# First layer's output tiles turned by an identity, halves added by VectorE

### What does this kernel compute?

```python
def _L0_gnn_ref(x1, x2, v, adj):
    q = x1.reshape(n, HEAD_SIZE, -1).transpose(1, 0, 2) * SCALE
    k = x2.reshape(n, HEAD_SIZE, -1).transpose(1, 0, 2)
    vv = v.reshape(n, HEAD_SIZE, -1).transpose(1, 0, 2)
    scores = jnp.einsum('hnd,hmd->hnm', q, k)
    scores = jnp.where(adj > 0, scores, NEG_FILL)
    attn = jax.nn.softmax(scores, axis=-1)
    out = jnp.einsum('hnm,hmd->hnd', attn, vv)
    return out.transpose(1, 0, 2).reshape(n, -1)

h = jnp.maximum(_layernorm(x, axis=-1), 0.0)
x = x + _L0_gnn_ref(h, L0_gnn_x2, L0_gnn_v, adj)
# the second layer follows, with additive attention over the same adj
```

### What does the change do?

The matmul that turned the output tile and added its two halves at once (moving operand: two 64-wide identities above each other) is replaced by a plain transpose with the 128-wide identity. The transposed tile goes to the PSUM columns in which the unit's output was summed up. VectorE then adds the two halves to the residual one after the other, each scaled, in four operations in place of two, with a semaphore between the first two and the last two. The second layer keeps the old form.

```diff
--- before.py
+++ after.py
@@ -349,7 +349,7 @@
             mm.then_inc(s["tf"], 1)
 
 
-def attend0(nc, x, x1, v_sb, mask, early, early_loads, adj, keys, values, q_dram, mask_dram, ident, stacks, sem):
+def attend0(nc, x, x1, v_sb, mask, early, early_loads, adj, keys, values, q_dram, mask_dram, ident, stack4_sb, sem):
 
 
 
@@ -359,7 +359,7 @@
     STEPS, FLIP_STEPS = BLK, NB // 2
     W = UNITS
     UP = 2 * GROUPS
-    stack2, stack4 = stacks
+    stack4 = stack4_sb
     with ExitStack() as ctx:
         sb = lambda n, shape, dt: ctx.enter_context(nc.sbuf_tensor("b_" + n, shape, dt))
         z = sb("z", [P, 2, G8, QTR], F32)
@@ -379,7 +379,7 @@
         o_ps = ctx.enter_context(nc.psum_tensor("b_o_ps", [P, 2, 512], F32))
         s = {n: sem("b_" + n) for n in (
             "scores", "masked", "top", "max", "exp", "flipped", "turned", "evac", "pv", "o_copied", "den", "o_turned",
-            "sums", "added", "conv", "passed_pe", "passed_dve", "passed_pool")}
+            "sums", "half", "added", "conv", "passed_pe", "passed_dve", "passed_pool")}
         q_in = [sem(f"b_q_in{i}") for i in range(2)]
         key_in = [sem(f"b_key_in{i}") for i in range(2)]
         v_in = [sem(f"b_v_in{i}") for i in range(2)]
@@ -660,9 +660,8 @@
                 sl = (u.j + du) % 2
                 pe.wait_ge(s["o_copied"], u.at(1, du + 1))
                 for sub in range(SUB):
-                    mm = pe.matmul(o_ps[:, sl, 256 + DH * sub:256 + DH * sub + DH],
-                                   o_sb[:, sl, sub * P:(sub + 1) * P], stack2[:], start=True, stop=True,
-                                   skip_group_check=True)
+                    mm = pe.transpose(o_ps[:, sl, sub * P:(sub + 1) * P], o_sb[:, sl, sub * P:(sub + 1) * P],
+                                      ident[0][:])
                 mm.then_inc(s["o_turned"], 1)
 
             def body(u):
@@ -750,11 +749,16 @@
                 nc.vector.reciprocal(rinv[:, sl], o_ps[:, sl, 384:384 + SUB]).then_inc(s["sums"], 1)
                 dve.wait_ge(s["sums"], u.at(1, du + 1))
                 dve.wait_ge(res_in[parity], u.loop * 4 + 16 * ((u.j + du) // 4 + 1))
-                for sub in range(SUB):
-                    r = res[:, parity, sub, DH * sl:DH * sl + DH]
-                    ins = nc.vector.scalar_tensor_tensor(
-                        out=r, in0=o_ps[:, sl, 256 + DH * sub:256 + DH * sub + DH], scalar=rinv[:, sl, sub:sub + 1],
-                        in1=r, op0=ALU.mult, op1=ALU.add)
+                for e in range(2):
+                    if e:
+                        dve.wait_ge(s["half"], u.at(2, 2 * du + 2))
+                    for sub in range(SUB):
+                        r = res[:, parity, sub, DH * sl:DH * sl + DH]
+                        ins = nc.vector.scalar_tensor_tensor(
+                            out=r, in0=o_ps[:, sl, P * sub + DH * e:P * sub + DH * e + DH],
+                            scalar=rinv[:, sl, sub:sub + 1], in1=r, op0=ALU.mult, op1=ALU.add)
+                        if e == 0:
+                            ins.then_inc(s["half"], 1)
                 ins.then_inc(s["added"], 1)
 
             def body(u):
@@ -1206,7 +1210,7 @@
                     sp.dma_start(mask_rows[:, t, :], mask_dram[t]).then_inc(mask_in[t], 16)
 
             attend0(nc, x, x1_dram, v_sb, mask, early, early_loads, adj, keys, values, q_dram, mask_dram, idp,
-                    (stack2, stack4), sem)
+                    stack4, sem)
             prepare1(nc, x1_dram, early, early_in, w_sb, w_in, a, v1_dram, v_sb, f1_dram, part_dram, f2, idp, sem,
                      first_masks)
         attend1(nc, x1_dram, out, v1_dram, v_sb, mask_rows, mask_in, mask_dram, idp, stack2, sem, f1_dram, part_dram,
```

### Where does the old version spend its time?

The page is one execution under the profiler, slowest core; times in us unless marked ns, Lnnn a source line. Parts: engine busy times, 40 slices in busy tenths (PEclk is TensorE's granted clock), DMA queues, the critical chain, the costliest instruction groups (busy, mean ns, idle before and its releaser), DMA issues. The chain is left out here.

```text
span 4882.6 us, 140298 instructions
## 1 busy us (share of the span) xinstructions
PE 4719.6 (97%) x46594; PEld 2730.8 (56%) x46594; DVE 4620.8 (95%) x5400; ACT 3709.3 (76%) x5774; POOL 1247.2 (26%) x5134
## 2 busy tenths in 40 slices
PE   6999999999999999999897999999999999999999
PEld 3444444444444444444444666666666666666666
DVE  8999999999999999999788999999999999999998
ACT  4555566666666666666536999999999999999998
POOL 2555555555555555555300000000000000000000
PEclk9999999999999999999998999999999999999999
DMA  8555552232432334323232111322123111232120
GB/s 320 184 168 168 170 149 68 68 83 65 114 70 68 83 73 105 71 67 83 77 127 112 67 69 58 136 77 77 58 76 137 63 72 58 75 138 77 58 74 27
DMA packets 257482, 474.78 MB, mean 97 GB/s; under 512 B 52064, under 2 KB 150880, under 8 KB 232848
## 3 DMA queue, kind: packets, MB, share of 16 engines
q1 hardware_dynamic: 257424, 474.07, 31.3%
HBM read 406.42 MB, written 67.57 MB: 97 GB/s over the span
## 5 line engine op out<-in xcount | busy, mean ns | idle before, releaser
L779 ACT ACTIVATE b_z<-b_z,b_nm 128x1024 f32<-128x1024 f32 x1024 | 1168.9, 1142 | 689.3 <-POOLq L576 688.4
L730 DVE CUSTOM_DVE_ANT_0 b_z<-b_s_ps,mask 128x1024 f32<-128x1024 f32 x1024 | 1206.1, 1214 | 150.3 <-PE b_s_ps L599 149.0
L1113 ACT ACTIVATE d_z<-d_z,d_mx 128x1024 f32<-128x1024 f32 x1024 | 1173.9, 1146 | 106.3 <-DVE d_mx L1063 106.3
L980 PE MATMUL d_t_ps<-ident,d_z 128*128 128x128 f32 x8192 | 1035.7, 277 | 34.0 <-ACT d_pt L1133 27.0
L1133 ACT ACTIVATE d_pt<-d_t_ps 128x1024 f32<-128x1024 f32 x1024 | 1041.4, 1017 | 32.3 <-PE d_t_ps L980 32.3
L599 PE MATMUL b_s_ps<-b_k,b_q 64*32 64x512 f32 x16384 | 1023.5, 599 | 25.0 <-DVE b_mx L730 15.0
L980 PEld LDWEIGHTS d_t_ps<-ident,d_z 128*128 128x128 f32 x8192 | 885.3, 141 | 240.4 <-issue 174.6
L996 PE MATMUL d_o_ps<-d_pt,v 128*64 128x256 f32 x8192 | 997.8, 385 | 0.2 <-ACT d_pt L1133 0.2
L742 DVE STREAM_TRANSPOSE b_z<-b_z 128x1536 f32<-128x1536 f32 x512 | 908.2, 1774 | 4.4 <-ACT b_z L779 4.4
L1045 DVE SCALAR_TENSOR_TENSOR d_z<-d_f_low,f,d_f_bc 128x3072 f32<-128x3072 f32 x256 | 874.4, 3416 | 1.9 <-DMA d_f_low<-f 1.9
L1063 DVE CUSTOM_DVE_ANT_0 d_z<-d_z,mask,d_mx 128x3072 f32<-128x3072 f32 x256 | 873.9, 3414 | 0.2 <-DVE d_z L1045 0.2
(11 more groups left out here) (88 smaller groups left out, 2924.8 us busy)
## 6 DMA issues: line engine op xcount, KB each, us to landing
mask<-masks SPq DMA_DIRECT2D x128, 1024.0 KB, 6.7
mask<-masks SPq DMA_DIRECT2D x384, 256.0 KB, 6.5
b_adj<-in_adj SPq DMA_DIRECT2D x32, 2048.0 KB, 7.9
masks<-mask SPq DMA_DIRECT2D x128, 256.0 KB, 4.0
b_q<-queries SPq DMA_DIRECT2D x256, 64.0 KB, 2.2
d_f_bc<-f SPq DMA_DIRECT2D x8, 2048.0 KB, 7.0
d_f_low<-f SPq DMA_DIRECT2D x8, 1536.0 KB, 10.8
b_k<-in_keys SPq DMA_DIRECT2D x8, 1024.0 KB, 5.2
```

Source lines behind the costliest of these rows:

```text
L730: nc.vector.tensor_tensor_reduce(out=z[:, sl, g, :], in0=s_ps[:, bank:bank + 2, :].rearrange("p b n -> p (b n)"), in1=mask[:, slot, g, :], ...
L779: nc.scalar.activation(z[:, sl, g, :], z[:, sl, g, :], ACT.Exp, bias=nm[:, sl, g:g + 1], accum_out=rs[:, sl, g:g + 1]).then_inc(s["exp"], 1)
L980: mm = pe.transpose(t_ps[:, b % 4, (2 * i + sub) * P:(2 * i + sub + 1) * P], z[:, 2 * (u.j % 2) + sub, c * P:(c + 1) * P], ident[0][:])
L1113: nc.scalar.activation(zc, zc, ACT.Exp, bias=mx[:, v8, 1:2], scale=-1.0, accum_out=rs[:, v8, e:e + 1]).then_inc(s["exp"], 1)
```

### What were the times without the change?

| what | value |
|---|---|
| time, median of 3 (lowest to highest) | 4886.14 us (4884.27 to 4887.49) |
| the profiled execution | 4884.33 us, span 4882.6 us |
| TensorE matmul busy, whole span | 4719.6 us (97%) |
| VectorE busy, whole span | 4620.8 us (95%) |
| ScalarE busy, whole span | 3709.3 us (76%) |
| GpSimd busy, whole span | 1247.2 us (26%) |
| granted TensorE clock, mean | 0.991 |
| two score groups on TensorE (L599) at 1508.85 us | 1.95 us |
| one unit: from the L663 at 1505.52 us to the next at 1523.48 us | 17.96 us |

### Faster or slower?

New time over old: 1.0024, so close to no change.

| | median | lowest to highest | runs |
|---|---|---|---|
| before | 4885.73 us | 4882.05 to 4887.49 us | 12 |
| changed | 4896.52 us | 4894.07 to 4899.05 us | 12 |

The ratio is 1.0024, with a 95% interval of 1.0015 to 1.0033: 10.8 us slower. The changed kernel, run again beside a later experiment, gave 4891.94 us against 4882.40 us: a ratio of 1.0019 (1.0010 to 1.0029), 9.5 us slower. In what follows, each time is set against that of the kernel before the change measured together with it.

A forecast was written before the change was run, and what follows sets the result against it. TensorE's matmuls, without a gap, were taken to bound units without masks, and GpSimd the first 32 units. A centre of +0.03 us over 96 units gave +3 us, plus 1 us with masks: 4890 us, range 4872 to 4904 us.

The forecast's parts named there:

- TensorE's saving becomes a wait: Units without masks: TensorE arrives 0.3 us earlier, but its third and fourth score groups wait for masking of the first two.
- VectorE's added work just fills its hole: Between one unit's last masked group and the next unit's first: 0.56 us more work fills 0.57 us of idle time.
- The unit changes by -0.1 to +0.1 us: Each of 96 units without masks: centre +0.03 us, giving +3 us in all, between -10 and +10 us.
- Where masks are made: First 32 units, with GpSimd as the limit: the delay from the added work mostly absorbed, 1 us added.
- The faster end: Units without masks: all of TensorE's saving comes through, 0.3 us times 96, giving 4857 us.

### Why was the prediction right, and what it missed?

**The direction and the size.** The forecast was 4890 us, about 4 us slower, with 4872 to 4904 us as the range. The measured change is 10.8 us slower (ratio 1.0024), inside the range and on the forecast side, but over twice the size; measured again it was 9.5 us (1.0019). The forecast gave a change within 0.2% a chance of 0.58 and a slowdown beyond that 0.25; the measured change lies on the border of the two. That the time lay inside the range was in part luck: most of the slowdown comes from a cost that the forecast did not have.

**TensorE's saving becomes a wait: right.** The forecast took 0.3 us per unit off TensorE and let it vanish in the wait for the masking of the next unit's first groups. The turning of the tile went from 0.66 to 0.44 us, so 0.22 us were saved. With VectorE's four additions kept and TensorE's old form of turning the tile put back, the common units took 17.96 us in place of 17.92 us, and the 97 units without masks 1751.73 us in place of 1748.12 to 1749.29 us. With the plain transpose and only two additions, which leaves out half of the output, the kernel took 4869.62 us against 4882.86 us. The saving is there for the kernel that has idle time left on VectorE, and by these traces worth some 3 us to the kernel that has not.

**VectorE's added work just fills its hole: right.** The forecast was 0.56 us of work in a hole of 0.57 us. The additions went from 0.48 to 0.99 us, 0.51 us more; in the common unit the next masked group follows without idle time. The hole was 0.57 us in one unit and 0.48 us in the next, where the forecast had read a single unit; in the kernel before:

```profile
1492.25 1.23 DVE L730 CUSTOM_DVE_ANT_0 b_z<-b_s_ps,mask 128x1024 f32<-128x1024 f32 x1 [0.48 <-PE b_s_ps L599]
```

Three units of four took 17.92 us against 17.96 us.

**The unit changes by -0.1 to +0.1 us: wrong for one unit in four.** This is the step that failed. Over all 97 units without masks the mean is +0.06 to +0.07 us, inside that interval, but it is made of two kinds of unit. The forecast treated the hole as free and all units as alike. VectorE's program is a loop of 4 units whose last operations are these additions, and when the loop turns back, VectorE issues nothing for 0.46 us. Before the change that pause lay inside the hole and cost nothing: every unit took 17.96 us. With the hole filled, every fourth unit takes 18.39 us. That is the main cause of the measured slowdown: 23 such units add 9.9 us, and the common units give 3.0 us back. (Of the 11.5 us between the two profiled executions, 7.0 us come from this and 4.1 us from the units with masks, see below.) It was shown by moving the turn alone: with the same operations in the same order, and the loop turning back where VectorE waits 0.77 us for scores anyway, the long units are gone and the kernel takes 4883.88 us, against 4891.94 us for the changed kernel and 4882.40 us before the change, all measured together. With a loop of 16 units in place of 4, the long units stood 16 apart. Why VectorE issues nothing for 0.46 us at the turn is not shown.

**Where masks are made: not settled.** The forecast allowed 1 us in the first 32 units, with GpSimd as the limit. Twenty-five of these units (2 to 26) took 488.52 us before, 492.65 us in the first trace of the changed kernel and 488.80 us in its second. Among the five traces of kernels with four additions there, three took 488.75 to 488.80 us and two 492.50 and 492.65 us; the two traces with two additions took 488.44 and 488.52 us. So in these traces the stretch falls into one of two rhythms with four additions, and the slower one costs 4 us. GpSimd's copies go with it, in the slower trace of the changed kernel first and then in the faster:

```profile
L566 POOL COPY b_top<-b_mx 32x2 f32<-32x2 f32 x306 | 102.5, 335 | 77.9 <-POOL b_nm L575 34.9 <-POOL b_top L566 33.5 <-DVE b_mx L729 9.4
```

```profile
L566 POOL COPY b_top<-b_mx 32x2 f32<-32x2 f32 x306 | 98.0, 320 | 79.4 <-POOL b_top L566 33.6 <-POOL b_nm L575 30.2 <-DVE b_mx L729 15.6
```

The same 306 copies (100 to 600 us) took 102.5 and 98.0 us. What chooses between the two rhythms was not tried, nor whether the old kernel ever takes the slower. The trace shows what may make the copies longer: a copy of GpSimd that starts while VectorE makes the mask lasts until the mask is done. In the kernel before:

```profile
391.12 1.18 DVE L713 TENSOR_SCALAR mask<-b_adj 128x2048 bf16<-128x2048 int32 x1
```

```profile
391.27 1.08 POOL L566 COPY b_top<-b_mx 32x2 f32<-32x2 f32 x1 [0.40 <-POOL b_nm L575]
```

The copy ends at 392.35 us, just after the mask at 392.30 us; an undisturbed one takes 0.18 us. So the length of GpSimd's chain depends on how the two engines stand to each other. The Trainium skill, in "SBUF — State Buffer", section "Who interferes with whom", says that VectorE and GpSimd share a pair of ports by an exclusive lock; the two rows agree with it.

**The faster end.** The forecast named 4857 us if all of TensorE's saving came through. With the transpose and only two additions, 13.2 us came through, 0.13 us per unit rather than 0.3 us; the shorter turning of the tile had saved only 0.22 us on TensorE.

### What carries over to other kernels?

Idle time on an engine may already be in use: the turn of its loop costs nothing only as long as it lies in a wait. Before a hole is filled with new work, look at what else stands there, and compare the units of a loop one by one, since a cost that comes once per pass is lost in the mean of a group of rows. Where the hole is needed, the loop can be cut at another wait; a longer body has fewer turns but need not be cheaper.

### What was not expected of the hardware?

The turn of VectorE's loop took 0.46 us with 4 units in its body and 2.94 to 3.15 us with 16, and with the long body 55 packets of instructions came in over the units without masks, against 6. The pause of some 3 us cost more than itself: behind it TensorE's granted clock was 0.57 over 8 us at one turn and 0.79 at the other four, and the units were 4.0 to 5.6 us longer. With the long body the kernel was 26.3 us slower than before the change (4909.15 against 4882.86 us), though it turned back a quarter as often. And two executions of the same program differed by 3.9 us in one stretch of 25 units (492.65 and 488.80 us), where GpSimd's copies and VectorE's mask making meet.
